# Second attention: the four chunks of a head's turned weights copied by two engines in turn

## The edit

For each head, chunks 0 to 3 of the transposed weights are copied out of their banks. Before, ScalarE copied all four of the first head and VectorE all four of the second. Now the sum of head and chunk decides: ScalarE copies chunks 0 and 2 of the first head and 1 and 3 of the second, VectorE the others. The place of the jobs in the list, the banks and all other work stay as they are. The multiplication by v now waits for the last copy of each engine.

```diff
     def emptier(j):
-        if j[0] == "v" or (j[0] == "t" and j[2] == 0):
+        if j[0] == "v" or (j[0] == "t" and (j[2] + j[3]) % 2 == 0):
             return "act"
         return "dve"
...
-                    wait_emptied(pe, ("t", d, 0, NC - 1))
                     wait_emptied(pe, ("t", d, 1, NC - 1))
+                    wait_emptied(pe, ("t", d, 1, NC - 2))
                     wait_emptied(pe, ("v", b, p // (HP // 2), NT - 1))
...
                     elif j[0] == "v":
                         copy_v(j)
-                    elif j[0] == "t" and j[2] == 0:
+                    elif j[0] == "t" and emptier(j) == "act":
                         copy_turned(j)
```

## The program it belongs to

```python
q, k, v = x @ Wq, context @ Wk, context @ Wv        # x: 256 rows, context: 1601 rows, D = 128
dots = einsum('bhnd,bhmd->bhnm', q, k) * 64 ** -0.5 # 16 heads of 64
dots = dots - (1.0 - mask)[:, None, :, None] * 1e6
attn = softmax(dots, axis=-1)
out = einsum('bhnm,bhmd->bhnd', attn, v)
x = x + out.reshape(b, n, 1024) @ Wout + bout
```

## Baseline

| what | before |
|---|---|
| time, median of 3 runs | 693.44 us |
| the profiled execution's own time | 690.63 us |
| its span on the slowest core | 688.8 us (other cores 685.3 to 688.8) |
| granted TensorE clock of the cores, mean | 0.972 to 0.988 |
| TensorE busy | 630.8 us (92%) |
| VectorE busy | 479.1 us (70%) |
| ScalarE busy | 435.6 us (63%) |
| GpSimd busy | 293.0 us (43%) |

### One profiled run, no edit

How to read it: one execution, slowest core, us unless ns; L and a number is a source line. 1 busy time by engine, 2 the same in 40 slices (tenths; PEclk the granted TensorE clock), 3 DMA queues, 4 the chain that set the end, 5 groups by cost and what they waited for, 6 DMA issues and landing times. The chain is left out here.

```text
span 688.8 us, 15435 instructions; the slowest of 8 cores (685.3 to 688.8 us)
## 1 busy us (share of the span) xinstructions
PE 630.8 (92%) x5582; PEld 356.9 (52%) x5582; DVE 479.1 (70%) x1131; ACT 435.6 (63%) x1255; POOL 293.0 (43%) x437
## 2 busy tenths in 40 slices
PE   5689999999999797699999999999999999998777
PEld 3433323442222453366666666666766666766635
DVE  3479999888888554577766676767576767776356
ACT  2489999899999654555555555555455555555224
POOL 2002224134546100464546454646566676653104
PEclk9999999999999999899999999999999999999989
DMA  6226840000000001000000001000000000000000
GB/s 105 84 62 143 224 97 2 1 3 1 1 1 1 2 1 35 1 1 2 1 2 1 1 2 32 1 2 1 2 1 2 21 16 6 2 2 1 1 1 16
DMA packets 25729, 15.21 MB, mean 22 GB/s; under 512 B 14387, under 2 KB 23477, under 8 KB 25526
## 3 DMA queue, kind: packets, MB, share of 16 engines
q1 hardware_dynamic: 25654, 14.22, 8.7%
HBM read 10.67 MB, written 0.26 MB: 16 GB/s over the span
## 5 line engine op out<-in xcount | busy, mean ns | idle before, releaser
L791 ACT ACTIVATE a_e<-a_score,a_neg_max 128x256 f32<-128x256 f32 (+1 forms) x416 | 189.0, 614 | 17.0 <-DVE a_neg_max L886 16.9
L1690 DVE TENSOR_SCALAR_CACHE_REDUCE a_e<-a_score,mask_fill 128x577 f32<-128x577 f32 (+1 forms) x128 | 131.8, 1048 | 89.9 <-PE a_score L1453 89.9
L1635 POOL TENSOR_SCALAR a_e<-a_e,a_recip 128x1601 f32<-128x1601 f32 x64 | 102.5, 1608 | 150.3 <-DVE a_recip L1702 150.3
L886 DVE TENSOR_REDUCE a_neg_max<-a_score 128x2 f32<-128x512 f32 (+1 forms) x208 | 136.8, 682 | 34.5 <-PE a_score L688 33.5
L1543 ACT ACTIVATE a_e<-a_e,a_least 128x1601 f32<-128x1601 f32 x64 | 103.9, 1626 | 73.6 <-DVE a_least L1697 73.6
L791 ACT ACTIVATION_READ_ACCUMULATOR a_e<-a_score,a_neg_max 128x1 f32 (+1 forms) x416 | 130.9, 348 | 0.0
L1431 PE MATMUL a_bank<-ident,a_e 128*128 128x128 f32 (+1 forms) x832 | 117.5, 281 | 8.2 <-POOL a_e L1635 6.9
L1470 PE MATMUL a_out_acc<-a_eT,v 128*64 128x128 f32 (+1 forms) x1664 | 118.3, 280 | 0.0
L1431 PEld LDWEIGHTS a_bank<-ident,a_e 128*128 128x128 f32 (+1 forms) x832 | 92.0, 142 | 38.0 <-issue 25.2
L1470 PEld LDWEIGHTS a_out_acc<-a_eT,v 128*64 128x64 f32 (+1 forms) x1664 | 88.3, 136 | 27.7 <-issue 24.8
L1536 ACT ACTIVATE a_eT<-a_bank 128x512 f32<-128x512 f32 (+1 forms) x128 | 58.0, 514 | 57.0 <-PE a_bank L1431 57.0
(11 more groups left out here) (219 smaller groups left out, 655.7 us busy)
## 6 DMA issues: line engine op xcount, KB each, us to landing
a_k_op<-a_k_parts SPq DMA_DIRECT2D x28, 100.1 KB, 2.2
a_mask_i<-in_mask_BxSxS_ik SPq DMA_DIRECT2D x2, 1089.0 KB, 10.9
a_mask_i<-in_mask_BxSxS_ik SPq DMA_DIRECT2D x2, 512.0 KB, 7.8
a_ctx_rows<-in_ctx SPq DMA_DIRECT2D x2, 512.0 KB
a_wkv_in<-in_L_xattn_Wkv SPq DMA_DIRECT2D x1, 1024.0 KB
a_ctx_rows<-in_ctx SPq DMA_DIRECT2D x2, 256.0 KB, 4.9
a_wq_in<-in_L_xattn_Wq SPq DMA_DIRECT2D x1, 512.0 KB
a_w_e_in<-in_L_ffn_ew SPq DMA_DIRECT2D x1, 512.0 KB
```

The costliest lines, as they stand in the source:

```text
L791: ex = nc.scalar.activation(e[n % SLOTS][0:r, i, :], score[w % SCORES][0:r, i % 2, :], ACT.Exp, bias=neg_max[n % SLOTS][0:r, i:i + 1], acc ...
L886: nc.vector.tensor_reduce(neg_max[n % SLOTS][0:r, w % 2 * 2:w % 2 * 2 + 2], score[w % SCORES][0:r, :, :], AX.X, ALU.max, negate=True).then ...
L1635: nc.gpsimd.tensor_scalar(x, x, recip[u % SLOTS][:, 0:1], 1.0, ALU.mult, ALU.mult).then_inc(s_norm, 1)
L1690: nc.vector.tensor_scalar(e[u % SLOTS][:, w], taken(i, half), sh.mask_fill[:, b * QT + q:b * QT + q + 1], None, ALU.add, ALU.min, accum_ou ...
```

## Expected

The prediction took TensorE to bound the second attention, so new waits are paid in full: 31 x 1.3 + 30 x 1.7 = 91 us on top of 693.4 gives about 785 us, range 768 to 802.

## On the chip

| | before | after |
|---|---|---|
| time, median of 4 runs | 693.26 us | 768.14 us (767.44 to 768.90) |
| the profiled execution's own time | 690.63 us | 768.90 us |
| its span on the slowest core | 688.8 us | 767.1 us |
| TensorE busy | 630.8 us (92%) | 643.6 us (84%) |
| VectorE busy | 479.1 us (70%) | 484.6 us (63%) |

The account below looks back on a forecast made before the run.

Parts of the forecast that it names:

- TensorE bounds the stage: Second attention before the change: TensorE busy 49.71 of 50 us, so a wait new on it is paid in full.
- The second head's wait: Second chunk's copy behind ScalarE's two exponentials: k projection refilling its bank waits 1.7 us, in 30 units.
- The first head's wait: Second chunk's copy behind VectorE's second take: fourth chunk's transpose waits 1.3 us in the mean, in 31 units.
- nearer 1.9 in the few units without a v projection: First head's fourth chunk, units lacking a v projection: new wait nearer 1.9 us, against some 1.2 otherwise.
- next to nothing to replace: On TensorE in the second attention: next to no existing wait whose place a new wait could take.
- The other side: Slack hidden in TensorE's modelled busy time, and evener copying load, remove both waits: about 691 us; within 2% given 0.03.

## Review

### Why the prediction was right in direction and range and too high in size

A unit is 128 query rows of one pair of heads, 32 on a core. In a unit TensorE computes the scores in two halves. Between the first half and the second (the first stretch) it transposes the four chunks of the first head's weights, between the second half and the next unit's scores (the second stretch) those of the second head. Transposes and projections write three banks of PSUM in turn, and each bank must have been copied out before it is refilled.

**The main cause.** The change puts one copy in each unit behind VectorE's second take of the scores out of PSUM and one behind ScalarE's two exponentials. TensorE had nothing to spare, and in most units it needs both banks before that. TensorE's new waits on one core are 27.5 us for VectorE's copies and 41.8 us for ScalarE's, where they were 1.3 and 0.3. With only the first head split the kernel took 719.9 us against 692.4, with only the second 741.7; with the whole split, but those two copies issued between the takes and between the exponentials, it took 698.2 us instead of 768.1. That last run shows that order is the cause: each engine has the same copies to do as in the changed kernel.

**TensorE bounds the stage, so each new wait is paid in full.** The forecast took this from 49.71 busy us in 50. It held. Each unit grew by the delay of its own waits, less what they covered of a wait that was there before, and they added up: 27.5 + 49.4 us for the two halves alone, 74.9 us together. The Trainium skill, on the page "Perfetto Trace Analysis", in the section "Identifying the Most-Contended Engine", calls matmul busy time a poor measure of the distance to roofline; here it was used for something else, to see whether there were gaps into which a wait could fall. TensorE's weight loads were busy for only 33.11 of those 50 us, and still there was no such gap.

**The second head's wait: 1.7 us, 30 times, 51 us.** The mechanism and the size were right: ScalarE's copy starts when the second exponential ends, and the k projection that refills the bank comes 1.65 us later than before. The count was wrong: of the 31 units with transposes the last three have no k projection, so it is 28 x 1.65 = 46.2 us.

**The first head's wait: 1.3 us, 31 times, 40 us. This is the step that failed.** Its mechanism is right for units with a v projection: VectorE copies the second chunk after its second take, and the fourth chunk's transpose waits. The forecast had some 1.2 us for such a unit, reading the transpose's start as about 566.2 us; in the trace it starts at 566.02, and the units with one v projection paid 1.31. Two things about it were wrong beyond that.

First, "nearer 1.9 in the few units without a v projection" was 0. The forecast took it for given that the fourth chunk always refills the second one's bank. With three banks in turn, what lies between decides (chunk 1 is the second, chunk 3 the fourth):

| jobs in order | banks in turn | the fourth chunk refills the bank of |
|---|---|---|
| chunks 0, 1, one v, chunks 2, 3 | A B C A B | chunk 1, copied late by VectorE |
| chunks 0, 1, 2, 3 | A B C A | chunk 0, copied at once by ScalarE |

The trace of the changed kernel has the transposes of such a unit in one piece, at the start of one on core 5:

```profile
642.58 1.67 PE L1431 MATMUL a_bank<-ident,a_e 128*128 128x128 f32 x13
```

The kernel with the first v projection moved ahead of the transposes shows it too: in units with one v projection the first stretch fell from 5.95 to 4.68 us, though all copies stayed where they were.

Second, units with two v projections paid 0.99 and not 1.31 us. Before the change, the second v projection had a wait of its own in them, for ScalarE's copy of the first. This is the weight load that opens it, in the trace of before:

```profile
459.20 0.33 PEld L1424 LDWEIGHTS a_bank<-wv,ctx 128*128 128x128 f16 x3 [0.38 <-ACT v L1528]
```

The new wait covers the old one, so only the rest is paid. The groups of the v projections show the old wait gone, before the change and with only the first head split (core 5 and core 3; the idle time ahead of them falls from 3.3 to 1.2 us):

```profile
L1424 PE MATMUL a_bank<-wv,ctx 128*128 128x512 f16 x117 | 31.8, 380 | 3.3 <-DVE a_k_in L1660 1.2
L1424 PE MATMUL a_bank<-wv,ctx 128*128 128x512 f16 x117 | 31.6, 379 | 1.2 <-DVE a_k_in L1660 1.2
```

The forecast had said that there was next to nothing to replace; there was this, in 15 units. The term is 15 x 0.99 + 9 x 1.31 = 26.6 us instead of 40. With both terms set right the sum is 72.8 us where 91 was forecast and 74.9 was measured. The time, 768.14, lies inside the range by 0.14 us only, and two of its four runs (767.72 and 767.44) lie below it. The two terms set right give 693.4 + 72.8 = 766.2 us, which is outside the range, so that the time fell inside is luck.

**The other side: slack that is hidden in the modelled busy time, and an evener load, 691 us.** Nothing of it showed. The load became evener only in time: in each unit either engine still copies three chunks of 512 keys and one of 65, as before. With this spread of the copies and the two late ones issued earlier the kernel took 698.2 us, which is 5.8 us more than the kernel before and not less.

**A filled bank waits for its engine's turn.** In one unit of the changed kernel the transposes into the second head's second bank had ended at 508.00 us, and ScalarE did its second exponential, 1.62 us from 508.52 on, before it copied at 510.13. The Trainium skill, on the page "PSUM — Partial Sum Buffer", in the section "Engine vs sequencer instructions", says that the queues of ScalarE and VectorE are strictly first in, first out. The trace agrees.

### What to carry to other kernels

Before work is moved between engines, look at what stands ahead of it in the new engine's program, and when TensorE next needs the buffer that it frees; how much each engine has to do said little here. A copy that stood behind 2.6 to 3.2 us of other work cost nothing where its bank was refilled late, and 1.0 to 1.65 us in each unit where it was refilled soon. Where buffers are used in turn, write down the turn for every kind of step, those with fewer jobs too, as a job more or less changes who waits for whom. Count the steps that have the waiting job, and subtract a wait that is already there.

### What the runs showed of the hardware

The new waits are 1 to 1.5 us long and come twice in 13 to 15 us. With them the granted TensorE clock now and then fell inside the stage, on some cores and not on others, where before the change, on the profiled core, it stood at 1.00 in every stretch from 300 to 650 us. Core 0 of the changed kernel in three stretches (bounds and length, then the busy us of TensorE, its weight loads, VectorE, ScalarE and GpSimd; the clock is the third entry from the end):

```profile
505.00:512.00 7.00, 5.52 (x64) 3.82 (x60) 3.73 (x10) 3.98 (x6) 1.60 (x1) 1.00 0.00 0
512.00:515.40 3.40, 3.40 (x22) 1.47 (x19) 1.09 (x4) 0.28 (x1) 2.52 (x3) 0.57 0.00 0
515.40:520.00 4.60, 4.03 (x37) 2.88 (x37) 2.90 (x6) 1.67 (x3) 3.22 (x4) 0.94 0.02 4
```

A clock of 0.57 is 1.2 GHz for most of the stretch, instead of 2.4. The scores that fell into it took 2.58 us, and those elsewhere 1.47:

```profile
512.30 2.58 PE L1453 MATMUL a_score<-k,a_qT 64*128 64x512 f16 x12
```

Ahead of this drop TensorE had been busy for 5.52 of 7 us. By its view of the cores the changed kernel ends at different times:

```profile
core 0: 767.1 us, clock 0.976
...
core 5: 761.0 us, clock 0.979
```

Core 0 fell so four times between 290 and 700 us and core 5 once, and from its first scores to its last core 0 took 435.5 us and core 5 431.9. Of these 3.6 us, 3.5 lie in three first stretches of core 0 in which a drop fell, each 1.1 to 1.2 us longer than the same stretch on core 5. The time is that of the slowest core, so such drops are of the size of the about 2 us by which the change costs more than its waits in the units (74.9 against 72.8 us). That they are just these 2 us is not shown, as one execution of each kernel was traced.

The traces of the other kernels show with which wait the drops came. From 290 us to the last scores no core of the kernel before had one, and none with only the first head split (waits of 1.1 us). With only the second head split (waits of 1.5 us) seven of eight cores had one to three, and that kernel took 49.4 us more where its unit waits give 46.2. The Trainium skill, on the page "TensorE: Matmul & The Clock Gate", in the section "A second HAM failure mode: psum-queue depth-cycling", tells of a kernel in which short idle times between groups of matmuls, from cycling through PSUM banks, made the clock swing. The traces agree in kind and in small measure: single drops, a few us in a stage of over 430.
